# Attention loop of an early-fusion block: value rows spread by transfers, one second norm, softmax scaling two units behind

## The chip, the cores and the metric

The kernel runs on one core of a Trainium2 chip. A core has a matrix engine (TensorE, PE in the profile, with its weight loads as PEld), three engines for elementwise work (VectorE, DVE; ScalarE, ACT; GpSimd, POOL) and SyncE (SP), which here only starts DMA transfers. Every engine works through its own instructions in order and waits on semaphores for the others. The metric is device time in microseconds: the kernel before took 1351.06 us, the median of 3 runs (1350.53 to 1357.54).

## The reference

32 images of 3x224x224 are cut into 14x14 patches of 16x16 and projected to 128 features; 77 text tokens are appended, so that an image has N = 273 tokens of 128 features. Then a block of attention with mixed heads and a routed feed-forward network follow. The part that the change touches:

```
h  = concat(patches @ w + b, txt)                       # 273 x 128
q, k, v = split(layernorm(h) @ w_qkv.T + b_qkv)         # 8 heads of 16
logits  = einsum('bhij,gh->bgij', rope(q) rope(k).T / 4, w_pre)
attn    = einsum('bhij,gh->bgij', softmax(logits), w_post)
h  = h + einsum('bhij,bhjd->bhid', attn, v) @ w_out.T + b_out
x  = layernorm(h)                                       # second norm
xn = layernorm(x) * ln_g + ln_b                         # the network's own norm, of x
# top 2 of 8 experts by xn @ Wg, each 128 -> 512 -> gelu -> 128; h = h + layernorm(x + combined)
```

So the second norm is a norm of a norm. The kernel folds w_pre into eight scaled copies of q and w_post into the values.

## The kernel before, in words

Three stages follow each other: a loop over the 32 images (attention, routing, rows scattered to HBM by expert), then 76 tiles of 256 routed rows through the experts, then the sums and the last norm. The change is in the first stage, except for one load.

The loop runs in steps, one per image, written out by hand for each engine: in step i, nine **units** u = 0..8 each take two of the 18 blocks of scores of image i (a block is 32 query tokens for 4 heads, 128 rows by 273 keys). Other images' work is laid between: projections of image i+1, tokens of i+2, the weighted products of i-1, the second norm of i-2, the routing of i-3. The functions `step` of the engines list what stands in which unit, and nothing else sets the order; loops of two steps are on the chip, the first eight and the last seven steps are written out.

One unit of softmax passes through the engines so:

- PE `scores(u)` (L1133): two products into one of two pairs of PSUM banks; waits for the exponentials of unit u-2, which read that pair.
- DVE `row_max(u)` (L832), then ACT `exps(u)` (L635): two exponentials with row sums, into `E`, a ring of EB = 3 buffers.
- DVE `row_sums(u)` (L827): the reciprocal of the sums, first in DVE's unit u+1, after a wait for `exps(u)`.
- ACT `scaled(u)` (L644): rows times the reciprocal, first in ACT's unit u+1, ahead of `exps(u+1)`.
- DVE `turn(u)` (L844): 32x32 transposes into `turned`, in unit u+2.
- PE `weighted` (L1150): products of `turned` with `VP`, the values times w_post, two per unit, summed in one bank over 18; `attn_out` (ACT, L653) copies the sum, `proj` (PE, L1161) projects it.

The values: `normedT` (ACT, L659) copies the transposed norm of an image four times over, so that `vproj` (PE, L1115) gets each block of 32 tokens on four groups of 32 partitions: 9 products in three thirds of PSUM bank MC; `values` (DVE, L820) multiplies each third by w_post for both head groups (128x768). The second norm: POOL's `norm2` and `kept2` (L470 to L488) work out both norms' factors, ACT's `normed2` (L675) writes y2, `xhat` (L685) scales y2 into the rows to be scattered. The rotary embedding: DVE `rope_mul` (L810, L812), two transfers by SP that swap the halves (L344), POOL `rope_add_q` and `rope_add_k` (L454, L461), ACT `q_scale` (L625): four of image i in units 0 to 3, four of image i+1 in units 5 to 8.

Of the kernel before, what the change touches and what calls it, by code (L numbers as in the profile page):

```python
# [25 lines left out]
B, C, IMG, P16 = 32, 3, 224, 16  # L26
HP = IMG // P16
TXT, D, NH, DH = 77, 128, 8, 16
NE, FH = 8, 512
# [3 lines left out]
NT = 3  # L33
# [10 lines left out]
EB = 3  # L44
# [39 lines left out]
def early_fusion_kernel(nc, x, txt, w_tok, w_qkv, small_in, w1, b2, w2, rope, tail, tiota,  # L84
# [5 lines left out]
    with ctx:  # L90
# [26 lines left out]
        b2c = sb("b2c", [128, NE * D])  # L117
# [21 lines left out]
        xnT = sb("xnT", [D, NB, HR, KB])  # L139
# [12 lines left out]
        E = sb("E", [128, EB, 2, NPAD])  # L152
        bvs = sb("bvs", [D, 2])
# [4 lines left out]
        nr2 = sb("nr2", [R, 2, NT])  # L158
        kept = sb("kept", [R, B, 2, NT])
        nm2 = sb("nm2", [R, NT])  # L160
        tv2 = sb("tv2", [R, 3, NT])
        rr2 = sb("rr2", [R, NT])
        y2 = sb("y2", [R, NT, D])
# [48 lines left out]
        def parts(buf, count, size, at=0):  # L212
# [20 lines left out]
        names = """tok_weights qkv_weights small_weights w1_loaded w2_loaded setup_gpsimd w1_hi bv_sum bv_cols bv_ps bout_sb  # L233
            weights_rounded b1_ps b1_kept x0 x1 txt_loaded kept_h swap_q swap_k
            tok_ps xnT_ps q_ps k_ps v_ps h0 bn1 bn2 bn3 stats1 stats2 stats3 rstd1 rstd1_steps xn xnT_sb hb sin_q sin_k
            rope_q rope_k q_sb k_sb q_scaled vp scores_ps max exp recip probs probsT av_ps attn_sb proj_ps h1
            rstd2 kept_norm rstd2_steps y2 xhat x2T_ps x2T_sb gate_ps gate_sb top8 logit_gap gap_exp choice_steps masks both
# [80 lines left out]
        def _(sp):  # L318
# [26 lines left out]

            def step(i, par):
                if here(i - 2):
# [12 lines left out]


            sp.wait_ge(S["w2_loaded"], 64)
# [49 lines left out]
        def _(pool):  # L412
            g_ = nc.gpsimd
            g_.memset(H0[:], 0.0).then_inc(S["setup_gpsimd"], 1)
            g_.memset(E[:], 0.0).then_inc(S["setup_gpsimd"], 1)
            g_.memset(oT[:], 0.0).then_inc(S["setup_gpsimd"], 1)
            g_.memset(mhalf[:], -0.5)
# [45 lines left out]
            def norm2(b):  # L463
# [6 lines left out]
                g_.tensor_tensor(tv2[:, 0], mv2[:, :, 1], epsT[:], ALU.add).then_inc(st, 1)  # L470
                pool.wait_ge(st, 6 * b + 1)
                g_.tensor_tensor(nr2[:, 0], tv2[:, 0], mhalf[:], ALU.pow).then_inc(st, 1)
                pool.wait_ge(st, 6 * b + 2)
                g_.tensor_tensor(nm2[:], mv2[:, :, 0], nr2[:, 0], ALU.mult)
                g_.tensor_tensor(tv2[:, 1], mv2[:, :, 1], nr2[:, 0], ALU.mult).then_inc(st, 1)
                pool.wait_ge(st, 6 * b + 3)
                g_.tensor_tensor(nr2[:, 1], nm2[:], mone[:], ALU.mult).then_inc(S["rstd2"], 1)

            def kept2(b):

                st = S["rstd2_steps"]
                g_.tensor_tensor(tv2[:, 2], tv2[:, 1], nr2[:, 0], ALU.mult).then_inc(st, 1)
                pool.wait_ge(st, 6 * b + 4)
                g_.tensor_tensor(tv2[:, 0], tv2[:, 2], epsT[:], ALU.add).then_inc(st, 1)
                pool.wait_ge(st, 6 * b + 5)
                g_.tensor_tensor(rr2[:], tv2[:, 0], mhalf[:], ALU.pow).then_inc(st, 1)
                pool.wait_ge(S["rstd2"], b + 1)
                g_.tensor_tensor(kept[:, bass.ds(b, 1)].rearrange("p a n t -> p (a n) t"), nr2[:],  # L488
                                 one3[:].unsqueeze(1).broadcast_to([R, 2, NT]), ALU.mult).then_inc(S["kept_norm"], 1)
# [46 lines left out]
            def scatter(j, par, k):  # L536

                if k == 0:
# [3 lines left out]
                for t in range(NT):  # L542
# [7 lines left out]
            def step(i, par):  # L550
                for u in range(NU):
                    if u == 1 and here(i - 3):
                        shares(i - 3)
                        both_masks(i - 3)
                        routed_columns(i - 3, 1 - par)
# [6 lines left out]
                    if u == 3 and here(i - 2):  # L562
                        kept2(i - 2)
# [821 lines left out]
```

## Time and profile before

| | us | 
|---|---|
| median of 3 runs | 1351.06 |
| the profiled execution's own time | 1348.94 |
| its span, first to last instruction | 1347.0 |
| PE busy over the span | 1165.0 (86%) |
| ACT busy | 999.3 (74%) |
| DVE busy | 985.2 (73%) |
| POOL busy | 782.7 (58%) |
| first scores at | 28.77 |

Busy time is the union of an engine's instructions; a matmul's end is modelled, so PE's share is an upper value. The shares are means over three stages with different limits. The loop of images takes the stretch from about 29 to 909 us, and in it the share of each engine is steady. The rows of waits name who waited, for whom, and how long in total; an engine's wait costs time only where that engine or one that waits for it sets the end.

### The profile page before, as it was taken

What the parts mean: (1) busy time and instruction counts of PE and PEld (TensorE: products, weight loads), DVE (VectorE), ACT (ScalarE), POOL (GpSimd) and SP (SyncE); (2) the same over time, 40 slices, a digit from 0 to 9 for tenths busy, and PEclk for the clock granted to TensorE, in tenths of its full rate; (3) what the DMA queues carried; (4) which work ended last, traced back from release to release, by engine and by line L of the source; (5) the groups of instructions that cost most, each with busy time, mean ns of one, the idle gap of its engine ahead of it and who ended that gap; (6) DMA issues with size and microseconds to landing.
All of it is one profiled execution on the core that took longest, in us unless ns stands there. A gap on an engine that the chain in (4) does not pass through costs nothing.

```text
span 1347.0 us, 29403 instructions
## 1 busy us (share of the span) xinstructions
PE 1165.0 (86%) x7082; PEld 984.4 (73%) x7083; DVE 985.2 (73%) x3131; ACT 999.3 (74%) x2880; POOL 782.7 (58%) x1585
## 2 busy tenths in 40 slices
PE   5888999899989999899989999984499999997774
PEld 4777777777777777777777777763499999995321
DVE  3778788888888888878888888863466666664665
ACT  1588888888888888888888888883255555553776
POOL 2113655665566665665566565667466666665766
PEclk8899999999999999999999999987699999998998
DMA  7111211112111211112111211100322222222663
GB/s 274 29 35 40 60 52 50 47 49 63 46 51 47 64 45 47 47 48 62 46 51 47 64 47 32 30 22 28 87 82 76 81 77 80 81 82 78 185 183 108
DMA packets 79436, 91.72 MB, mean 68 GB/s; under 512 B 13252, under 2 KB 69695, under 8 KB 78994
## 3 DMA queue, kind: packets, MB, share of 16 engines
q1 hardware_dynamic: 67504, 66.48, 17.4%
q0 software_dynamic: 11008, 19.06, 4.6%
q10 hardware_dynamic: 866, 5.55, 1.1%
q8 instruction: 20, 0.33, 0.1%
q14 instruction: 38, 0.31, 0.1%
HBM read 51.94 MB, written 30.64 MB: 61 GB/s over the span
## 4 chain that ended last, share of the span: by engine, by line
PE 49%; DVE 24%; issue 11%; ACT 8%; POOL 6%; DMA 2%; DVEq 1%; SPq 0%; ACTq 0%; POOLq 0%
PE PS L1133 10%; PE PS L1281 10%; PE PS L1150 7%; DVE turned L844 6%; PE PS L1082 6%; DVE bst L774 3%; PE PS L1268 3%; PE PS L1269 3%; PE PS L1270 3%; DVE nmax L832 2%; DVE VP L820 2%; ACT E L635 2%; PE PS L1115 2%; ACT qs L625 2%; PE PS L1256 1%
## 5 line engine op out<-in xcount | busy, mean ns | idle before, releaser
L1133 PE MATMUL PS<-kT,qs 128*128 128x273 f32 x1152 | 324.0, 404 | 58.7 <-ACT qs L625 54.2
L644 ACT ACTIVATE E<-E,rsum 128x273 f32<-128x273 f32 x576 | 269.0, 515 | 106.8 <-DVE rsum L827 106.6
L1150 PE MATMUL PS<-turned,VP 128*128 128x273 f32 x1152 | 315.8, 397 | 8.4 <-ACT oT L653 3.0
L1133 PEld LDWEIGHTS PS<-kT,qs 128*128 128x128 f32 x1152 | 206.5, 192 | 98.1 <-issue 49.3
L635 ACT ACTIVATE E<-PS,nmax 128x273 f32<-128x273 f32 x576 | 270.0, 473 | 5.0 <-DVE nmax L832 4.6
L1150 PEld LDWEIGHTS PS<-turned,VP 128*128 128x128 f32 x1152 | 217.1, 191 | 65.3 <-DVE VP L820 11.2
L832 DVE TENSOR_REDUCE nmax<-PS 128x2 f32<-128x546 f32 x288 | 206.2, 716 | 25.7 <-PE PS L1133 23.4
L544 POOL DMA_INDIRECT dram_routed<-xr,slu x192 | 190.8, 994 | 55.4 <-issue 55.4
L844 DVE STREAM_TRANSPOSE turned<-E 128x576 f32<-128x576 f32 x288 | 221.4, 769 | 0.0
L585 POOL DMA_INDIRECT dram_results<-arena,du x152 | 156.7, 1031 | 63.3 <-issue 62.3
L1281 PE MATMUL PS<-w2s,VP 128*128 x1216 | 147.7, 275 | 0.0
L734 ACT ACTIVATE VP<-PS,b1f 128x256 f32<-128x256 f32 x304 | 119.2, 474 | 33.8 <-PE PS L1270 33.8
L1281 PEld LDWEIGHTS PS<-w2s,VP 128*128 128x128 f32 x1216 | 142.2, 192 | 0.0
L625 ACT ACTIVATE qs<-qT,small 128x288 f32<-128x288 f32 x256 | 132.9, 521 | 8.7 <-POOL qT L454 8.7
L820 DVE TENSOR_TENSOR VP<-PS,small 128x768 f32<-128x768 f32 x96 | 91.3, 951 | 28.9 <-PE PS L1115 28.9
L635 ACT ACTIVATION_READ_ACCUMULATOR E<-PS,nmax 128x1 f32 x576 | 111.1, 193 | 0.0
L827 DVE RECIPROCAL rsum<-esum 128x2 f32<-128x2 f32 x288 | 44.5, 155 | 89.9 <-ACT E L635 89.7
L1082 PEld LDWEIGHTS PS<-wtok,arena 128*98 128x98 f32 x768 | 97.9, 171 | 12.0 <-issue 1.3
L725 ACT CAST rounded<-PS 128x256 fp32r<-128x256 f32 x76 | 28.3, 372 | 104.4 <-PE PS L1256 104.4
L1082 PE MATMUL PS<-wtok,arena 128*98 128x128 f32 x768 | 102.8, 280 | 0.3 <-DVE rc L812 0.2
L1268 PE MATMUL PS<-rounded 128*128 128x256 f32 x304 | 92.9, 305 | 0.2 <-issue 0.2
L495 POOL TENSOR_TENSOR ed<-ed,one 98x3 f32<-98x3 f32 x32 | 6.2, 193 | 143.8 <-ACT ed L690 143.8
(156 smaller groups left out, 2159.6 us busy)
## 6 DMA issues: line engine op xcount, KB each, us to landing
arena<-in_x SPq DMA_DIRECT2D x32, 588.0 KB, 3.8
arena<-dram_routed SPq DMA_DIRECT2D x76, 144.0 KB, 2.4
swapped<-rsn SPq DMA_DIRECT2D x128, 72.0 KB, 2.0
turned<-dram_results SPq DMA_DIRECT2D x32, 196.0 KB
dram_h<-H SPq DMA_DIRECT2D x32, 147.0 KB
w1hl<-dram_h SPq DMA_DIRECT2D x32, 147.0 KB
out<-VP SPq DMA_DIRECT2D x32, 98.0 KB
dram_routed<-xr,slu POOLq DMA_INDIRECT x192, 2.4
```

What stands on the lines that cost most here:

```text
L544: g_.indirect_dma_start(out=routed, out_offset=bass.IndirectOffsetOnAxis(ap=slu[0:rows, par, k, t:t + 1], axis=0), in_=xr[0:rows, par, t, ...
L585: g_.indirect_dma_start(out=results.rearrange("n (k d) -> (n k) d", k=2), out_offset=bass.IndirectOffsetOnAxis(ap=du[:, u, h, :], axis=0), ...
L625: nc.scalar.activation(qs[:, g // HR, :, g % HR, :], qT[:].rearrange("p (b n) -> p b n", b=NB), ACT.Copy, scale=wpre[:, g:g + 1]).then_inc ...
L635: nc.scalar.activation(E[:, u % EB, t, 0:N], PS[:, 2 * ((par + u) % 2) + t, 0:N], ACT.Exp, bias=nmax[:, u, t:t + 1], accum_out=esum[:, u, ...
L644: last = nc.scalar.activation(rows, rows, ACT.Copy, scale=rsum[:, u, t:t + 1])
L832: v.tensor_reduce(nmax[:, u], PS[:, b0:b0 + 2, 0:N], AX.X, ALU.max, negate=True).then_inc(S["max"], 1)
L844: v.transpose(to, E[:, u % EB]).then_inc(S["probsT"], 1)
L1082: last = mm(PS[0:R, MA, t * D:(t + 1) * D], xt[:, p, q, t * R:(t + 1) * R], wtok[:, q, :], start=(q == 0), stop=(q == QP - 1))
L1133: last = mm(PS[:, 2 * ((par + u) % 2) + t, 0:N], qs[:, g, block].rearrange("p a n -> p (a n)"), kT[:, par, 0:N], start=True, stop=True)
L1150: last = mm(PS[:, ACC, 0:N], VP[:, par, m // NB, m % NB, :], TA[:, par, m // NB, m % NB, 0:N], start=(m == 0), stop=(m == 2 * NB - 1))
L1268: mm(o, whi[:, cols], xhi[:, u % 2], start=True, stop=False)
L1281: last = mm(o, GT[:, u % 2, c, h * 128:(h + 1) * 128], w2s[:, bass.ds(e * FH + c * D, D)], start=(c == 0), stop=(c == FC - 1))
```

## The change

- **Scaling two units behind.** `scaled(u)` stands in ACT's unit u+2, `turn(u)` in DVE's unit u+3, the ring `E` has 6 buffers. On DVE `row_max` and `turn` now stand ahead of `row_sums`.
- **Values.** `normedT` copies once (128x288). `vproj` makes three products of 96 tokens; `kept_values` (ACT) copies their 96x384 result to `vsb`; SP's `spread_values` issues 12 transfers, each of 32 partitions by 3 blocks by 128, from `vsb` to the four partition groups of `spread`. From there DVE multiplies head group 0 (`values_low`, 128x384 and 128x768) and POOL head group 1 (`values_high`, three times 128x384).
- **Second norm.** One power of six columns on POOL gives both norms' factors; `xhat` on ACT goes from H1 to the scattered rows in one pass; y2 is gone.
- **Order.** PE's `weighted` stands last in each unit, shifted by one unit; `xn_T`, `queries`, `keys`, `tok`, `x2T_`, `gate`, `rank` and `proj` move by one to two units, as do `q_scale`, `xhat`, `x2_T`, `attn_out`, `gap_exp` on ACT, `rope_mul(1)`, `token_stats`, `top`, `experts` on DVE, `shares`, `rope_add_k`, `scatter` on POOL.
- **One load.** b2, the experts' second bias, shares the memory of `spread` and is loaded by SP after the loop instead of by ACT at the start.

On ACT, in the loop, two units before (L644 is `scaled`, L625 `q_scale`, L635 `exps`, L659 `normedT`):

```order
L644 ACTIVATE E<-E,rsum 128x273 [waits recip]
L644 ACTIVATE E<-E,rsum 128x273
L625 ACTIVATE qs<-qT,small 128x9x32 [waits scores_ps,q_sb]
L629 REGISTER_ALU
L633 REGISTER_ALU [waits max]
L635 ACTIVATE E,esum<-PS,nmax 128x273 [waits probsT]
L635 ACTIVATE E,esum<-PS,nmax 128x273
L656 REGISTER_ALU
L658 REGISTER_ALU [waits xnT_ps]
L659 COPY xnT<-PS 128x1152 [waits v_ps]
```

and on DVE the softmax part of a unit before (L827 `row_sums`, L832 `row_max`, L844 `turn`):

```order
L827 RECIPROCAL rsum<-esum 128x2 [waits exp]
L830 REGISTER_ALU
L832 TENSOR_REDUCE nmax<-PS 128x2 [waits scores_ps]
L844 STREAM_TRANSPOSE turned<-E 128x2x9x32 [waits av_ps,probs]
```

The same part on DVE now, with the start of the next (L854 `row_max`, L866 `turn`, L849 `row_sums`, L832 and L834 `rope_mul`):

```order
L854 TENSOR_REDUCE nmax<-PS 128x2 [waits scores_ps]
L866 STREAM_TRANSPOSE turned<-E 128x2x9x32 [waits av_ps,probs]
L848 REGISTER_ALU
L849 RECIPROCAL rsum<-esum 128x2 [waits exp]
L829 REGISTER_ALU
L831 REGISTER_ALU [waits q_ps]
L832 SCALAR_TENSOR_TENSOR rsn<-PS,small,cosT 128x288 [waits q_sb]
L834 SCALAR_TENSOR_TENSOR rc<-PS,small,cosT 128x288
L852 REGISTER_ALU
L854 TENSOR_REDUCE nmax<-PS 128x2 [waits scores_ps]
```

The reciprocal that waits for the exponentials moved behind the maximum that the exponentials of the next unit wait for, and the scaling that waits for the reciprocal stands a unit later.

On SP, one step before in the loop (L350 stores H1, L344 swaps the rotary halves of q, then of k, L332 and L324 load):

```order
L350 ISA [waits h1]
L350 DMA dram_h<-H 98x384
L344 DMA swapped<-rsn 64x288 [waits sin_q]
L344 DMA swapped<-rsn 64x288
L332 ISA [waits hb,xn]
L332 DMA H<-in_txt 77x128
L344 DMA swapped<-rsn 64x288 [waits sin_k]
L344 DMA swapped<-rsn 64x288
L324 ISA [waits tok_ps]
L324 DMA arena<-in_x 128x1176
```

and now (L355 is the spread, L364, L346, L334 and L326 the rest in the same order):

```order
L355 DMA spread<-vsb 32x3x128 [waits vp_high,vp_low,v_sb]
L355 DMA spread<-vsb 32x3x128 x11
L364 ISA [waits h1]
L364 DMA dram_h<-H 98x384
L346 DMA swapped<-rsn 64x288 [waits sin_q]
L346 DMA swapped<-rsn 64x288
L334 ISA [waits hb,xn]
L334 DMA H<-in_txt 77x128
L346 DMA swapped<-rsn 64x288 [waits sin_k]
L346 DMA swapped<-rsn 64x288
```

Twelve transfers now stand ahead of the swap of q on the one queue.

The core of the diff:

```diff
-EB = 3
+EB = 6
...
+            def spread_values(j):
+                sp.wait_ge(S["v_sb"], j + 1)
+                sp.wait_ge(S["vp_low"], j + 1)
+                sp.wait_ge(S["vp_high"], j + 1)
+                for n in range(VT):
+                    for a in range(HR):
+                        sp.dma_start(vrep[a * KB:(a + 1) * KB].rearrange("p (r n) d -> p r n d", n=VT)[:, :, n],
+                                     vsb[n * KB:(n + 1) * KB]).then_inc(S["swap_v"], 16)
...
+                g_.tensor_tensor(nm2[:], mv2[:, :, 0], mone[:], ALU.mult)
+                g_.tensor_tensor(tv2[:, 0], mv2[:, :, 1], epsT[:], ALU.add)
+                g_.tensor_scalar(tv2[:, 1], mv2[:, :, 1], 1.0 + EPS, EPS * EPS, ALU.mult, ALU.add).then_inc(st, 1)
+                pool.wait_ge(st, 2 * b + 1)
+                g_.tensor_tensor(nr2[:, 0:2], tv2[:], mhalf[:].unsqueeze(1).broadcast_to([R, 2, NT]), ALU.pow
...
+            def values_high(b, par, r):
+                pool.wait_ge(S["swap_v"], 16 * VT * HR * (b + 1))
+                if not below(b, 2):
+                    pool.wait_ge(S["av_ps"], NU * (b - 1))
+                done = g_.tensor_tensor(VP[:, par, 1, 3 * r:3 * r + 3], vrep[:, 3 * r:3 * r + 3],
+                                        wpost[:, 1].unsqueeze(1).broadcast_to([128, 3, D]), ALU.mult)
...
-                nc.scalar.copy(xnT[:], PS[:, MA, 0:NPAD].rearrange("p (b n) -> p b n", b=NB).unsqueeze(2).broadcast_to(
-                    [D, NB, HR, KB])).then_inc(S["xnT_sb"], 1)
+                nc.scalar.copy(xnT[:], PS[:, MA, 0:NPAD]).then_inc(S["xnT_sb"], 1)
+            def kept_values(b):
+                act.wait_ge(S["v_ps"], b + 1)
...
+                nc.scalar.copy(vsb[:], PS[0:VT * KB, MC, 0:3 * D].rearrange("p (r d) -> p r d", r=3)
...
-            def normed2(j):
...
-                    last = nc.scalar.activation(xr[:, par, t, 0:D], y2[:, t, :], ACT.Copy, scale=rr2[:, t:t + 1])
+                    last = nc.scalar.activation(xr[:, par, t, 0:D], H1[:, t, :], ACT.Identity, bias=nr2[:, 3, t:t + 1],
+                                                scale=nr2[:, 1, t:t + 1])
...
-                    j, before = done_before(i, u, 1)
+                    j, before = done_before(i, u, 2)
                     if here(j):
-                        scaled(j, before)
...
+            def values_low(b, par, first, last):
+                dve.wait_ge(S["swap_v"], 16 * VT * HR * (b + 1))
...
+                done = v.tensor_tensor(VP[:, par, 0, first:last], vrep[:, first:last],
+                                       wpost[:, 0].unsqueeze(1).broadcast_to([128, last - first, D]), ALU.mult)
...
-                for n in range(3):
-                    last = mm(PS[:, MC, n * D:(n + 1) * D], xnT[:, 3 * r + n].rearrange("p a n -> p (a n)"),
+                for r in range(3):
+                    last = mm(PS[0:VT * KB, MC, r * D:(r + 1) * D], xnT[:, r * VT * KB:(r + 1) * VT * KB],
                               wqkv[:, 2 * D:3 * D], start=True, stop=True)
...
-                    if u in (4, 5, 6) and here(i + 2):
-                        tok(i + 2, par, u - 4)
+                    if u in (3, 4, 5) and here(i + 2):
+                        tok(i + 2, par, u - 3)
...
+                    if u == 7 and here(i + 1):
+                        vproj(i + 1)
+                    if u == 8 and here(i):
+                        weighted(i, par, 0)
+                    if u < 8 and here(i - 1):
+                        weighted(i - 1, 1 - par, u + 1)
+                    if u == 8 and here(i - 1):
+                        proj(i - 1)
```

## Rows read from the trace of the kernel before

**Rows 1.** PE's first scores of unit 4 in two steps running (start, duration).

```profile
403.97 1.18 PE L1133 MATMUL PS<-kT,qs 128*128 128x273 f32 x4 [1.36 <-ACT qs L625]
...
431.46 1.18 PE L1133 MATMUL PS<-kT,qs 128*128 128x273 f32 x4 [1.46 <-ACT qs L625]
```

**Rows 2.** Busy time by engine, 400 to 500 us (length; busy and count; clock; DMA share).

```profile
400.00:500.00 100.00, 91.37 (x517) 76.53 (x517) 82.23 (x243) 88.19 (x265) 62.81 (x143) 1.00 0.18 53
```

**Rows 3.** Waits between 100 and 850 us (total, times, longest).

```profile
POOL ed L495 <- ACT ed L690: 127.9, 27, 8.4
...
ACT E L644 <- DVE rsum L827: 82.0, 136, 1.0
DVE rsum L827 <- ACT E L635: 71.6, 83, 1.5
PE PS L1133 <- ACT qs L625: 46.5, 50, 1.8
POOL dram_routed L544 <- issue: 45.3, 157, 2.2
```

**Rows 4.** Groups of instructions by line, whole run (busy, mean ns of one).

```profile
L820 DVE TENSOR_TENSOR VP<-PS,small 128x768 f32<-128x768 f32 x96 | 91.3, 951 | 28.9 <-PE PS L1115 28.9
...
L1115 PE MATMUL PS<-wqkv,xnT 128*128 128x128 f32 x576 | 80.0, 275 | 1.1 <-DVE VP L820 1.1
...
L675 ACT ACTIVATE y<-H,nr 98x128 f32<-98x128 f32 x96 | 40.4, 484 | 17.7 <-POOL nr L477 15.7
...
L659 ACT COPY xnT<-PS 128x1152 f32<-128x1152 f32 x32 | 35.4, 1105 | 4.9 <-PE PS L1092 4.9
...
L685 ACT ACTIVATE xr<-y,rr 98x128 f32<-98x128 f32 x96 | 31.5, 391 | 5.4 <-POOL rr L486 3.1
...
L446 POOL TENSOR_TENSOR HB<-H,small 98x384 f32<-98x384 f32 x32 | 32.0, 1001 | 1.3
...
L472 POOL TENSOR_TENSOR nr<-tv,mhalf 98x3 f32<-98x3 f32 x32 | 28.2, 880 | 2.5
...
L653 ACT COPY oT<-PS 128x273 f32<-128x273 f32 x32 | 12.1, 379 | 0.0
```

**Rows 5.** The chain that ended last: spacing of PE's groups in one step (start, length).

```profile
407.44 0.92 PE PS L1133 x4
408.36 0.92 PE PS L1150 x4
409.28 0.87 PE PS L1082 x8
...
412.87 0.67 PE PS L1115 x6
```

**Rows 6.** DVE in the timeline of one step, units 7, 8 and 0 (start, duration).

```profile
416.11 0.38 DVE L788 TENSOR_TENSOR H<-PS,small 98x256 f32<-98x256 f32 x1
...
417.60 0.13 DVE L827 RECIPROCAL rsum<-esum 128x2 f32<-128x2 f32 x1
...
418.97 0.85 DVE L799 TENSOR_SCALAR xn<-H,mv,rs 98x128 f32<-98x128 f32 x3
...
419.74 0.95 DVE L820 TENSOR_TENSOR VP<-PS,small 128x768 f32<-128x768 f32 x1
...
420.69 0.15 DVE L827 RECIPROCAL rsum<-esum 128x2 f32<-128x2 f32 x1
...
422.08 0.11 DVE L865 COPY hold<-gl 98x1 f32<-98x1 f32 x1
```

**Rows 7.** DVE in the timeline, end of unit 0.

```profile
423.63 0.16 DVE L827 RECIPROCAL rsum<-esum 128x2 f32<-128x2 f32 x1
```

**Rows 8.** SP's transfers in one step (start, duration).

```profile
401.11 1.12 SPq L344 DMA_DIRECT2D swapped<-rsn  x2
```

**Rows 9.** SP, nine transfers issued in a row after the loop.

```profile
950.59 4.92 SPq L367 DMA_DIRECT2D dram_routed<-tailt  x9
```

**Rows 10.** DMA issues, 400 to 456 us (count, KB each, median us to landing).

```profile
swapped<-rsn SPq DMA_DIRECT2D x9, 72.0 KB, 2.0
```

More of the change, by code:

```diff
@@ L541, in scatter @@
                     carry_wait(par)
-                for t in range(NT):
+                for k, t in [divmod(n, NT) for n in range(first, first + count)]:
                     rows = R if t < 2 else TXT
@@ L668, in x2_T, with xhat @@
                                      ).then_inc(S["x2T_sb"], 1)
-            def normed2(j):
+            def xhat(j, par):
                 act.wait_ge(S["rstd2"], j + 1)
-                if not below(j, 1):
-                    act.wait_ge(S["xhat"], j)
-                for t in range(NT):
-                    last = nc.scalar.activation(y2[:, t, :], H1[:, t, :], ACT.Identity, bias=nr2[:, 1, t:t + 1],
-                                                scale=nr2[:, 0, t:t + 1])
-                last.then_inc(S["y2"], 1)
-            def xhat(j, par):
-                act.wait_ge(S["y2"], j + 1)
-                act.wait_ge(S["rstd2_steps"], 6 * j + 6)
                 if not below(j, 2):
@@ L916, in step @@
                 for u in range(NU):
+                    if here(i):
+                        row_max(i, par, u)
+                    j, before = done_before(i, u, 3)
+                    if here(j):
+                        turn(j, par if u >= 3 else 1 - par, before)
                     j, before = done_before(i, u, 1)
@@ L919, in step @@
                         row_sums(j, before)
-                    if here(i):
-                        row_max(i, par, u)
-                    j, before = done_before(i, u, 2)
-                    if here(j):
-                        turn(j, par if u >= 2 else 1 - par, before)
-                    if u == 0 and here(i - 3):
-                        top(i - 3)
-                        experts(i - 3)
                     if u == 1 and here(i - 2):
@@ L931, in step @@
                         rope_mul(i + 1, 0)
-                    if u == 2 and here(i):
-                        values(i, par, 2)
+                    if u == 3 and here(i + 1):
+                        rope_mul(i + 1, 1)
                     if u == 3 and here(i - 3):
@@ L940, in step @@
                         v.tensor_tensor(b1f[:], PS[:, ACC, 0:NE * FC], b1c[:], ALU.add).then_inc(S["b1_kept"], 1)
[L941 to L945 removed]
+                    if u == 4 and here(i):
+                        values_low(i, par, 0, 3)
+                    if u == 5 and here(i):
+                        values_low(i, par, 3, NB)
+                    if u == 6 and here(i + 2):
                         token_stats(i + 2, par)
+                    if u == 7 and here(i - 2):
+                        logits(i - 2)
+                        top(i - 2)
                     if u == 8 and here(i + 2):
                         normed(i + 2, par)
[L949 to L950 removed]
                     if u == 8 and here(i - 2):
[L952 removed]
+                        experts(i - 2)
             steps(step)(dve)
```

193 lines of the change are left out of this document (88 added, 105 removed).

## The prediction

> **What bounds the kernel now.** First I looked for the stretch that the change touches: the loop of images, from the first scores to about 909 us. Two like groups of scores, one step apart, start at 403.97 and 431.46 us [rows 1], so a step takes 27.49 us, and 32 of them 880 us. All terms below are therefore per step.
>
> Then the busy time in a window inside the loop [rows 2]: of 100 us PE has 91.4, ACT 88.2, DVE 82.2, POOL 62.8. Times 27.49 that is 25.1, 24.2, 22.6 and 17.3 us per step. No engine fills the step: it is 2.4 us longer than PE's work and 3.3 us longer than ACT's. So the question is which wait keeps them apart, and the list of waits answers it [rows 3]. In 750 us, some 27 steps, ACT waits 82.0 us for `rsum`, 136 times: 3.0 us per step, nearly all of its idle time. DVE waits 71.6 us for ACT's exponentials before that same reciprocal, 2.7 us per step. This is one round trip: ACT ends `exps(u)`, DVE takes the reciprocal, ACT goes on with `scaled(u)`, and neither has anything else in hand. PE waits 46.5 us for ACT's `qs`, 1.7 us per step; rows 1 show it ahead of unit 4, whose scores need the eighth `q_scale`, a unit before. These are consequences of a late ACT and of an order in which work of one engine piles up.
>
> **The change part by part.**
>
> *Scaling two units behind.* `scaled(u-2)` now needs a reciprocal that DVE finished while ACT did `exps(u-1)`, so the round trip is off the path, and with six buffers no exponential waits for a transpose. On DVE the maximum no longer stands behind the reciprocal's wait. This frees up to 3.0 us on ACT. What is late next is then an engine's own work, so the floors matter.
>
> *ACT's floor.* `normedT` falls from 1.105 us for 1152 columns to about 0.40 for 288 (a copy of 273 takes 0.379): -0.7. y2 goes: 40.4 / 32 = 1.26. `xhat`, 31.5 / 32 = 0.98, becomes the kind that y2 was: +0.3. `kept_values` copies 384 columns: between 0.38 and 0.53, taken as 0.5 [rows 4]. In sum -1.2: 24.2 becomes 23.0.
>
> *PE's floor.* Of 18 passes per step for the values, 80.0 / 32 = 2.5 us busy [rows 4], six stay. In the chain six passes take 0.67 us [rows 5], so twelve save 1.34, or 1.67 by busy time: 25.1 becomes 23.4 to 23.8. The modelled ends overstate PE, so I take the lower.
>
> *DVE's floor.* Three products of 768 columns at 0.951 go, 2.85 us [rows 4]; two stay at 384 and 768 columns, 0.5 and 0.95. In sum -1.4: 21.2. That the inputs now come from SBUF is not in the trace; I take the same price.
>
> *POOL's floor.* Added are three products of 128x384, each 1.0 by `HB`, which has as many columns [rows 4]: +3.0. Two powers of three columns at 0.88 become one of six: between once 0.88 and twice, so 0 to -0.9. 17.3 becomes 19.4 to 20.3, plus 45.3 / 27 = 1.7 us of issue gaps between the scatters [rows 3]: 21 to 22. It has waited 4.7 us per step for `ed` alone [rows 3], and that room is what hides the 3.0; without it, they would be paid in full.
>
> *SP and the spread.* Twelve transfers stand ahead of H1's store and the swap of q. Two swaps take 1.12 us [rows 8] and nine in a row 4.92 [rows 9], so 0.55 each: 6.6 us from `kept_values` in ACT's unit 8, then 2.0 to landing [rows 10]. That is over in unit 3 (a unit is about 2.7 us), and `values_low` stands in units 4 and 5. The swap of q follows DVE's unit 2, so it is held up by 1 us at most, and `q_scale(i+1)` begins only in unit 5. Cost nothing, covered by two units of slack. As a bound from below, an issue at 0.35 per transfer changes nothing either; the bound from above is the last rival.
>
> *Order.* Floors hold only if an engine's work is spread evenly, for PE can run two units ahead of ACT at most (two pairs of banks). So I cut the new step into thirds. PE: scores and weighted are 0.92 each per unit, and units 3 to 5 also hold 3 x 0.87 of tokens and a transpose [rows 5]: 3 x 1.84 + 2.61 + 0.3 (the transpose's three passes, at half of the row of six) = 8.4. DVE, units 6 to 8: reciprocal, maximum and transpose take 422.08 - 420.69 = 1.39 per unit, `token_stats` 417.60 - 416.11 = 1.49, the norm 419.74 - 418.97 = 0.77 [rows 6], the top two and the experts 423.63 - 422.08 = 1.55 [rows 6, 7]; 4.17 + 3.81 = 8.0, with the gate's copy 8.1. Units 0 to 2: ACT's third of 23.0, 7.7. In sum 24.2 us. I add 0.4 for the hand-overs between engines, a choice: 24.6.
>
> *Edges.* One unit more of depth at the end of the loop, against one pass less in its last norms: nothing. b2 is loaded behind the last store of H1, and its first reader is an expert tile after the table; nothing.
>
> *Sum.* 27.49 - 24.6 = 2.9 us per step; over 31 steps (the first is held by the loads and the setup) 90 us. From 1348.9, the profiled execution's own time, 1259; the median of the runs is 2.1 us above it, so **1261 us**.
>
> **A rule of the skill.** `HB` on POOL took 1.00 us [rows 4] beside DVE's work, whose large products have one input in PSUM. The Trainium skill (GPSIMD Engine Reference, Key points) says that POOL shares its SBUF interfaces with VectorE and contends with instructions that have two SBUF inputs, which `values_low` now is. If each held the other up for all of its 1.45 us, POOL's floor would be near 23.5, still under 24.6; rival B is what more than that would make. No row shows such a pair in the loop.
>
> **The rivals.**
>
> *A, the engines pack fully.* The floors alone set the step: 23.4 by PE. For it: clock at 1.00 and waits that are mostly the one round trip. Against: the thirds. 4.1 x 31 = 127: 1224 us.
>
> *B, POOL becomes the bound.* Its 21 to 22 us run in order, and its waits don't all go: norm1 still waits for DVE's unit 6, and behind it stand a product, four scatters and the next step's shares and second norm, which `xhat` in ACT's unit 3 needs. If the old wait of 4.7 us stays, POOL needs 21.6 + 4.7 = 26.3. For it: 127.9 us of waiting. Against: the wait is for ACT's `ed`, which now comes in unit 8. 1.2 x 31 = 37: 1314 us.
>
> *C, the wait only moves.* The round trip goes, but PE or DVE was as late anyway, since PE's own work leaves just 2.4 us of the step, and the copy of the products' sum, now in ACT's unit 8, is waited for by `weighted` and `proj` ahead of the next scores. Then the step stays at 27.3 to 27.6: 1351 us.
>
> *D, slower: the spread on SP's queue.* One chain runs in every step: `kept_values` (unit 8), twelve issues, H1's store and the swap of q (0.55 + 1.1, and 2.0 to landing), POOL's addition of 288 columns (three quarters of `HB`'s 1.0), `q_scale` in unit 5, then ACT's units 5 to 8, four ninths of 24.6 or 10.9 us. With t per transfer it is 12 t + 15.3 us. At 0.55 it is 21.9 and hidden; it sets the step from t = 0.78, and from t = 1.02 the kernel is slower than before. At t = 1.2 the step is 29.7: 2.2 x 31 = 68, 1419 us. For it: the sources are 32 partitions only, and nothing like that is in the trace. Against: the issue took 0.55 for 64 partitions and for 128 alike [rows 8, 9]. The Trainium skill (DMA: Bandwidth & Descriptors, Rules for kernel authors) says that transfers under 64 KB are mostly overhead, and these have 48; the swaps have 72 and the row shows that overhead overlapped.
>
> **How the numbers follow.** The forecast, steps of 24.0 to 25.3 us, 1239 to 1285: 0.50. A: 0.13. B, 1285 to 1335: 0.17. C: 0.08. D: 0.12. The range takes A's price and most of B: 1222 to 1330, which leaves out D, C and the ends of A and B, some 0.2. The forecast's own range is 1239 to 1285. About 0.5% is what a measurement of this kernel can tell from no change; faster by more is the forecast, A and B: 0.80; within it C: 0.08; slower D: 0.12.
>
> **What would show it.** In the profile after: scores of the same unit 24 to 25 us apart; ACT's wait for `rsum` gone from the list of waits, DVE's for the exponentials small; ACT's busy share of the loop near 94%; 12 passes fewer per step on PE; spread transfers 0.5 to 0.6 us apart; `q_scale` not waiting for POOL. B shows as waits of `xhat` or DVE's norm for POOL, with POOL busy near 80%; C as waits of the same size on PE, for `oT` or `xnT`; D as ACT waiting for `qT` with SP still issuing. Wrong would be the forecast if the step is above 25.3 us with no engine above 93%.

## The result, and the profile after

The changed kernel takes 1246.11 us, the median of 4 runs (1245.22 to 1248.24), against 1350.8 us, the median of 4 runs of the kernel before: a ratio of 0.922 (95% interval 0.918 to 0.926), 104.7 us less. 1261 us was forecast, in a range of 1222 to 1330.

First, where the time went. The profiled execution spans 1244.3 us, 102.7 less than before. The scores of the first image and of the last unit of the last image bound the loop; before, in PE's timeline (start, duration):

```profile
28.77 3.63 PE L1133 MATMUL PS<-kT,qs 128*128 128x273 f32 x8 [2.14 <-ACT qs L625]
```

```profile
908.06 1.08 PE L1133 MATMUL PS<-kT,qs 128*128 128x273 f32 x4
```

and after:

```profile
27.26 1.36 PE L1151 MATMUL PS<-kT,qs 128*128 128x273 f32 x4 [3.35 <-ACT qs L646]
```

```profile
805.56 1.19 PE L1151 MATMUL PS<-kT,qs 128*128 128x273 f32 x4 [0.23 <-ACT E L656]
```

The stretch between the two was 879.3 us and is 778.3 us: 101.0 of the 102.7 us. Another 1.5 us come from the earlier start, and what follows the loop is as long as it was (438.9 and 438.7 us). A step now takes 24.3 us (778.3 / 32) and took 27.5 (879.3 / 32). Busy time of the whole run (us, share, count), from the page of the changed kernel:

```profile
PE 1114.7 (90%) x6698; PEld 923.6 (74%) x6699; DVE 937.3 (75%) x3099; ACT 950.1 (76%) x2816; POOL 867.3 (70%) x1585
```

and in a window of the loop, the same columns as in [rows 2]:

```profile
400.00:500.00 100.00, 96.78 (x530) 78.43 (x529) 87.73 (x281) 92.52 (x288) 79.67 (x152) 1.00 0.32 83
```

All but POOL do less work in the run, and every one is busier in the loop: PE 96.8 of 100 us, ACT 92.5, DVE 87.7, POOL 79.7. Times 24.3 that is 23.5, 22.5, 21.3 and 19.4 us per step. The waits between 100 and 800 us, some 28 steps, answer to [rows 3]:

```profile
DVE nmax L854 <- PE PS L1151: 67.5, 142, 1.1
ACT E L656 <- DVE nmax L854: 46.7, 91, 1.1
...
POOL rs L452 <- DVE mv L801: 40.4, 28, 4.2
...
PE PS L1121 <- ACT xnT L680: 12.0, 28, 0.7
...
PE PS L1169 <- ACT oT L674: 9.3, 29, 1.3
...
POOL ed L515 <- ACT ed L708: 1.2, 1, 1.2
```

The two lines of `rsum` are gone, POOL's wait for `ed` is 1.2 us instead of 127.9, and PE no longer waits for `qs`. What is left for ACT and DVE is the maximum: DVE waits for PE's scores, ACT for DVE's maximum. On PE two small waits stand, for `xnT` and for `oT`. The chain that ended last, one step of it (start, length; a line that stands for the pieces in between is left out):

```profile
401.62 0.75 PE PS L1121 x2
...
405.96 0.92 PE PS L1151 x4
...
414.43 0.93 PE PS L1151 x4
...
416.03 0.77 DVE turned L866
...
423.95 0.74 DVE nmax L854
...
425.83 0.30 ACT xnT L680
426.18 0.75 PE PS L1121 x2
```

From 401.62 to 414.43 + 0.93 = 415.36 us it is PE's work without a break of over 0.1 us, from the queries in unit 1 to the scores of unit 6; from there to 423.95 + 0.74 = 424.69 it is DVE's, with `token_stats`, `top`, the norm and the experts; then ACT's exponentials and its copy `xnT` hand back to PE at 426.18, 24.56 us later.

### The profile page after: what moved, and what is told of

The parts are those of the page before. It is cut to its first block, busy times and chain, and to the rows that moved or that the text cites. A ratio compares the mean times of both kernels' runs of the same rounds, so it can differ in the third digit from the quotient of the medians.

```text
span 1244.3 us, 28860 instructions
## 1 busy us (share of the span) xinstructions
PE 1114.7 (90%) x6698; PEld 923.6 (74%) x6699; DVE 937.3 (75%) x3099; ACT 950.1 (76%) x2816; POOL 867.3 (70%) x1585
## 4 chain that ended last, share of the span: by engine, by line
PE 56%; DVE 22%; issue 8%; POOL 6%; ACT 5%; DMA 2%; DVEq 1%; SPq 0%; POOLq 0%; ACTq 0%
PE PS L1169 11%; PE PS L1151 11%; PE PS L1296 11%; PE PS L1103 6%; DVE turned L866 6%; DVE nmax L854 4%; PE PS L1283 3%; PE PS L1285 3%; PE PS L1284 3%; DVE bst L796 3%; PE PS L1121 2%; DVE xn L821 2%; POOL dram_routed L564 2%; ACT E L656 2%; PE PS L1271 1%
## 5 line engine op out<-in xcount | busy, mean ns | idle before, releaser
L1169 PE MATMUL PS<-turned,VP 128*128 128x273 f32 x1152 | 321.6, 402 | 11.4 <-ACT oT L674 11.0
L656 ACT ACTIVATE E<-PS,nmax 128x273 f32<-128x273 f32 x576 | 276.0, 487 | 68.2 <-DVE nmax L854 63.5
L1151 PE MATMUL PS<-kT,qs 128*128 128x273 f32 x1152 | 315.0, 396 | 8.4 <-ACT E L656 5.0
L854 DVE TENSOR_REDUCE nmax<-PS 128x2 f32<-128x546 f32 x288 | 206.6, 717 | 87.3 <-PE PS L1151 83.3
L1151 PEld LDWEIGHTS PS<-kT,qs 128*128 128x128 f32 x1152 | 217.3, 191 | 53.3 <-ACT E L656 6.1
L1169 PEld LDWEIGHTS PS<-turned,VP 128*128 128x128 f32 x1152 | 200.2, 191 | 52.1 <-issue 18.8
L866 DVE STREAM_TRANSPOSE turned<-E 128x576 f32<-128x576 f32 x288 | 221.1, 768 | 0.0
L646 ACT ACTIVATE qs<-qT,small 128x288 f32<-128x288 f32 x256 | 128.6, 530 | 8.2 <-POOL qT L471 8.2
L656 ACT ACTIVATION_READ_ACCUMULATOR E<-PS,nmax 128x1 f32 x576 | 115.9, 201 | 0.0
L1103 PEld LDWEIGHTS PS<-wtok,arena 128*98 128x98 f32 x768 | 93.9, 169 | 15.4 <-issue 8.7
L506 POOL TENSOR_TENSOR VP<-spread,small 128x384 f32<-128x384 f32 x96 | 96.2, 1003 | 1.1
L1283 PE MATMUL PS<-rounded 128*128 128x256 f32 x304 | 93.0, 306 | 0.2 <-issue 0.2
L1285 PE MATMUL PS<-rounded 128*128 128x256 f32 x304 | 86.1, 283 | 0.0
L1284 PE MATMUL PS<-rounded 128*128 128x256 f32 x304 | 86.1, 283 | 0.0
```

What stands on the lines that cost most here:

```text
L646: nc.scalar.activation(qs[:, g // HR, :, g % HR, :], qT[:].rearrange("p (b n) -> p b n", b=NB), ACT.Copy, scale=wpre[:, g:g + 1]).then_inc ...
L656: nc.scalar.activation(E[:, (par * NU + u) % EB, t, 0:N], PS[:, 2 * ((par + u) % 2) + t, 0:N], ACT.Exp, bias=nmax[:, u, t:t + 1], accum_ou ...
L854: v.tensor_reduce(nmax[:, u], PS[:, b0:b0 + 2, 0:N], AX.X, ALU.max, negate=True).then_inc(S["max"], 1)
L866: v.transpose(to, E[:, (par * NU + u) % EB]).then_inc(S["probsT"], 1)
L1103: last = mm(PS[0:R, MA, t * D:(t + 1) * D], xt[:, p, q, t * R:(t + 1) * R], wtok[:, q, :], start=(q == 0), stop=(q == QP - 1))
L1151: last = mm(PS[:, 2 * ((par + u) % 2) + t, 0:N], qs[:, g, block].rearrange("p a n -> p (a n)"), kT[:, par, 0:N], start=True, stop=True)
```

## Experiments

All ratios are to the kernel before, from runs on the same chip (1348.7 to 1350.8 us on the chips used), and a difference of two kernels is that of their medians. The quoted text in each experiment is what was expected before it ran.

**The softmax lag alone undone.** In the changed kernel, scaling is one unit behind again, the transposes two, and the reciprocal stands ahead of the maximum:

```diff
-                    j, before = done_before(i, u, 2)
+                    j, before = done_before(i, u, 1)
                     if here(j):
-                        scaled(j, par if u >= 2 else 1 - par, before)
+                        scaled(j, par if u >= 1 else 1 - par, before)
```

> The changed kernel with only the softmax order put back: scaling one unit behind, transposes two, the reciprocal first in DVE's unit (the ring of six buffers stays). Theory 'round trip': the wait of ACT for the reciprocal, 3.0 us per step before, comes back, and most of it costs: a step of 26.5 to 27, 1315 to 1335 us, with ACT waiting some 2.5 us per step for rsum. Rival 'order': the gain came from the evened order and the work taken out, and the lag is worth little: 1246 to 1265 us, with the wait for rsum there but covered.

1275.1 us, ratio 0.943 (0.938 to 0.949): 29 us slower than the changed kernel, 0.9 us per step. Neither range held it. The waits are back, nearly as large as before:

```profile
DVE rsum L849 <- ACT E L656: 76.7, 113, 1.0
ACT E L665 <- DVE rsum L849: 66.6, 194, 1.0
...
PE PS L1169 <- ACT oT L674: 35.3, 28, 1.6
```

66.6 us over 28 steps are 2.4 us per step of ACT, and the step grew by 0.9. ACT's 46.7 us for the maximum, 1.7 per step, are not among its waits any more: the round trip took their place, and the difference of the two is 0.7 us. On PE, the fullest engine, the wait for `oT`, the sum that ACT copies, rose from 9.3 to 35.3 us, 0.9 us per step: as much as the step grew.

**The softmax lag alone done.** In the kernel before, the lag and the ring of six, DVE's maximum and transposes ahead of the reciprocal, and the weighted products and the copy of their sum one unit later (the small buffers of the last stage lie in the memory of `swapped`, to make room):

```diff
-EB = 3
+EB = 6
...
-                    j, before = done_before(i, u, 1)
+                    j, before = done_before(i, u, 2)
...
-                    if u >= 7 and here(i):
-                        weighted(i, par, u - 7)
+                    if u == 8 and here(i):
+                        weighted(i, par, 0)
```

> The kernel before with only the softmax order changed: scaling two units behind, transposes three, ring of six, the weighted products and the copy of their sum one unit later, all else as before. Theory 'round trip and evenness both': ACT's wait for rsum goes, but the work stays uneven; the largest engine of each third of a step (DVE 9.0 in units 0 to 2 with top, experts, residual, values; ACT 8.5 in units 3 to 5; PE 8.6 in units 6 to 8) adds up to 26.0 us, so 1300 to 1315 us. Rival 'the lag is all': 24.5 us per step, 1255 us. Rival 'the lag is nothing': 1350 us.

1307.2 us, ratio 0.967 (0.961 to 0.973), inside the range of the first theory: 42 us less than before, 1.3 us per step. The wait for `rsum` is gone, and its place is taken by this:

```profile
DVE nmax L833 <- PE PS L1134: 61.2, 77, 1.3
ACT E L636 <- DVE nmax L833: 54.5, 93, 0.9
```

61.2 and 54.5 us, about 2 us per step each: DVE now waits for PE's scores and ACT for DVE's maximum. PE's own wait for `qs` fell from 46.5 to 21.3 us between 100 and 850 us and did not go, as it did in the changed kernel. So the round trip was real, but other waits stood behind it, and taking it away alone gives 1.3 of its 3.0 us.

**The values as before.** In the changed kernel, the norm is copied four times over, nine products and DVE's product from PSUM come back, in PE's units 4, 7 and 0 and DVE's units 5, 8 and 0, and the transfers and POOL's products go:

```diff
-                    if u == 7 and here(i + 1):
-                        vproj(i + 1)
+                    if u == 4 and here(i + 1):
+                        vproj(i + 1, 0)
+                    if u == 7 and here(i + 1):
+                        vproj(i + 1, 1)
...
-                    if u == 4 and here(i):
-                        values_low(i, par, 0, 3)
+                    if u == 0 and here(i):
+                        values(i, par, 2)
+                    if u == 5 and here(i + 1):
+                        values(i + 1, 1 - par, 0)
+                    if u == 8 and here(i + 1):
+                        values(i + 1, 1 - par, 1)
```

> The changed kernel with the values made as before: the norm copied four times over, nine products per image in three thirds (PE units 4, 7 and 0), DVE multiplying each third from PSUM (units 5, 8 and 0); no spread transfers, no copy of the values on ACT, no products on POOL. Softmax lag, second norm and all other order as changed. PE gets 12 passes more (1.34 us), DVE 1.4 us more, ACT 0.2 us more, POOL 3 us less per step. Theory 'PE is the bound now' (97% busy in the loop): the step grows by what PE gains, 1.3 to 1.5 us, 1287 to 1295 us. Rival 'the spread is a wash, the wait for it eats what it saves': 1240 to 1255 us. Rival 'DVE's heavy units decide': its third product stands in unit 8, 0.95 us, and a step grows by 0.5 to 0.9 us, 1262 to 1275 us.

1304.0 us, ratio 0.966 (0.965 to 0.968): 58 us slower than the changed kernel, 1.8 us per step, more than all theories had. The chain of its step shows why (start, length):

```profile
403.76 1.02 ACT xnT L654
...
413.95 0.69 PE PS L1105 x6
...
426.00 0.85 DVE VP L809
```

Not only PE's passes stand in the chain (0.69 us for the six of unit 4), but also the copy of 1152 columns at 1.02 us where the copy of 288 had 0.30, and DVE's product at 0.85 ahead of the norm. That is 0.69 + 0.72 + 0.85 = 2.3 us, of which 1.8 arrive. PE's wait for `xnT` grows with it, from 12.0 to 30.7 us:

```profile
PE PS L1090 <- ACT xnT L654: 30.7, 26, 1.5
```

**One more pass of ACT.** The three instructions that the fused second norm saved, put back ahead of `xhat`, their output unused:

```diff
+                for t in range(NT):
+                    nc.scalar.activation(y2[:, t, :], H1[:, t, :], ACT.Identity, bias=nr2[:, 2, t:t + 1],
+                                         scale=nr2[:, 0, t:t + 1])
```

> The changed kernel with a second pass of ACT over the rows of the second norm put back ahead of xhat (its output is not used): three instructions, 1.2 us of ACT per step in unit 3. It doubles the one cost that the fused norm took away on ACT. Theory 'PE is the bound, ACT has room': the transpose of xhat on PE waits 0.3 to 0.8 us longer and the rest is covered, 0 to 0.5 us per step, 1246 to 1262 us. Rival 'ACT's floor sets the step': 1.2 us per step, 1284 us.

1249.4 us, ratio 0.925 (0.923 to 0.927), the median of six runs (1246.98 to 1261.00): 3 us, within that scatter, so some 0.1 us per step at most for 1.2 us of work. ACT has room in unit 3; the fused norm's saving on ACT is worth little here.

**Twice as many transfers.** Each of the twelve cut in two halves of 64 columns:

```diff
-                        sp.dma_start(vrep[a * KB:(a + 1) * KB].rearrange("p (r n) d -> p r n d", n=VT)[:, :, n],
-                                     vsb[n * KB:(n + 1) * KB]).then_inc(S["swap_v"], 16)
+                        for c in range(2):
+                            cc = slice(c * D // 2, (c + 1) * D // 2)
+                            sp.dma_start(vrep[a * KB:(a + 1) * KB].rearrange("p (r n) d -> p r n d", n=VT)[:, :, n, cc],
+                                         vsb[n * KB:(n + 1) * KB, :, cc]).then_inc(S["swap_v"], 16)
```

> The changed kernel with each of the 12 spread transfers cut into two of half the columns: 24 per step, 24 KB each. Twelve took 7.77 us of SP in the changed kernel. Theory 'the queue is a chain with a known slack': 24 take 14 to 15.5 us, the swap of q comes 6 to 7 us later, q_scale in unit 5 waits for it, and the step is 24 transfers plus 15.2 us, 29 to 30.5 us: 1395 to 1445 us. Rival 'SP is off the path even then': 1246 us.

1430.0 us, ratio 1.058 (1.050 to 1.065): inside the range of the first theory, and slower than the kernel before. SP's timeline (start, duration) and the waits that follow from it:

```profile
420.99 15.45 SPq L357 DMA_DIRECT2D spread<-vsb  x24
...
437.10 1.17 SPq L346 DMA_DIRECT2D swapped<-rsn  x2
```

```profile
POOL qT L473 <- DMA swapped<-rsn: 145.4, 19, 8.3
ACT qs L648 <- POOL qT L473: 117.3, 23, 6.1
```

24 issues take 15.45 us, the swap of q follows behind them and H1's store, POOL's `qT` waits 145.4 us for it, and ACT's `qs` for that. So rival D's delay is there, and the step is as was worked out for it, 30.2 us (24 steps by ACT's copies of `xnT`, at 120.75 and 846.60); the twelve transfers stay under it. How it closes to the next spread is only in part as D had it. The chain that ended last shows two ways (start, length):

```profile
419.92 0.99 POOL VP L508
...
420.99 0.65 SPq L357
...
443.45 2.02 PE PS L1171 x4
```

The first step closes over POOL's third product, which the next spread waits for too, the second over PE and ACT's copy `vsb`. On this second way PE's clock is part of the price: PE had waited 3.78 us for `x2T`, its granted clock between 442.2 and 447.3 us was 0.50, the lower of its two levels (1.2 GHz), and four weighted products took 2.02 us there, against 0.94 in the same step at 448.53. Over the window from 400 to 500 us the clock was 0.91.

**The weighted products ahead in each unit.** The changed kernel with PE's two weighted products straight behind the scores, the other work last:

```diff
                     if here(i):
                         scores(i, par, u)
+                    if u == 8 and here(i):
+                        weighted(i, par, 0)
+                    if u < 8 and here(i - 1):
+                        weighted(i - 1, 1 - par, u + 1)
```

> The changed kernel with PE's weighted products straight behind the scores of each unit, ahead of the other work, as they stood before. Theory: the order inside a PE unit matters only where another engine waits for what stands last; tok, queries, keys and vproj come 0.92 us later, and the chain through xnT, queries and rope_mul gets that longer, while weighted no longer fills the waits for xnT and the sum's copy: 0.3 to 0.9 us per step, 1255 to 1275 us. Rival: PE is full either way and it is within 0.5% of the changed kernel, 1240 to 1252 us.

1230.6 us, ratio 0.911 (0.905 to 0.916): 15 us faster than the changed kernel. Both expectations missed, the first by its sign. This part of the change costs time. Its waits:

```profile
DVE nmax L854 <- PE PS L1151: 41.4, 68, 1.1
...
PE PS L1169 <- ACT oT L674: 9.9, 30, 1.4
...
POOL rs L452 <- DVE mv L801: 5.4, 7, 3.8
...
PE PS L1121 <- ACT xnT L680: 3.4, 11, 0.7
```

PE's wait for `xnT` falls from 12.0 to 3.4 us, DVE's for the scores from 67.5 to 41.4, POOL's `rs` from 40.4 to 5.4. To see whether `xnT` itself was the cause, one instruction of the changed kernel was moved, ACT's copy `xnT` from unit 1 to unit 0:

```diff
-                    if u == 1 and here(i + 1):
-                        normedT(i + 1)
...
+                    if u == 0 and here(i + 1):
+                        normedT(i + 1)
                     if here(i):
                         exps(i, par, u)
```

> The changed kernel with one instruction moved: ACT's copy of the transposed norm (xnT) from the start of unit 1 to unit 0, ahead of exps(0), where ACT idles for the maximum. Theory 'xnT': the kernel with the weighted products ahead is 15 us faster because they fill PE's wait for xnT (12.0 us in 28 steps, 0.43 us per step); then this move, which takes the same wait away in another way, gives 10 to 15 us too: 1231 to 1236 us. Rival 'something else in the order of PE's units': no gain, 1243 to 1250 us.

1243.7 us, ratio 0.926 (0.919 to 0.932): not to be told from the changed kernel, as the rival had it. The wait for `xnT` is gone, and another of the same size stands in its place:

```profile
PE PS L1103 <- DVE rc L834: 11.1, 27, 0.4
```

PE now waits 11.1 us for `rc`, DVE's rotary product of q, ahead of the tokens' products in unit 3. The queries come earlier, but DVE's product still stands in DVE's unit 2, behind its softmax work. So it was not this one wait. My reading, which the two runs support but do not single out: with the weighted products last, each piece of work that waits for another engine stands where it stops PE; ahead, they give each of those pieces 0.92 us more.

**What is left with the weighted products ahead.** Three moves, the first two each on that kernel, the third on top of the second:

```diff
-                    if u == 7 and here(i + 1):
+                    if u == 8 and here(i + 1):
                         vproj(i + 1)
```

> The kernel with the weighted products ahead in each unit (1230.64 us), and the values' products moved from PE's unit 7 to unit 8, between the scores and the weighted product that waits for the copy of the last sum. The wait for the copy was 9.9 us over 28 steps, 0.35 us per step. Theory: it is filled, and the step loses 0.3 us, 1218 to 1224 us. Rival: kept_values on ACT, in the same unit, comes to wait for the products instead, and the spread starts later: 1228 to 1240 us.

1229.1 us (ratio 0.913, 0.909 to 0.916): no difference from 1230.6. The wait for the copy was not filled, it is 9.2 us where it was 9.9.

```diff
-                    if u == 8 and here(i - 2):
-                        experts(i - 2)
+                    if u == 0 and here(i - 3):
+                        experts(i - 3)
```

> The kernel with the weighted products ahead in each unit (1230.64 us), and the three instructions of experts, 0.6 us of DVE, moved from unit 8 to unit 0 of the next step. In its chain DVE's turn, token_stats, turn, top, turn, norm, experts and maximum follow each other from unit 6 to unit 0. Theory 'DVE's heavy stretch sets a third of the step': the step loses 0.3 to 0.6 us, 1211 to 1222 us. Rival 'POOL's masks and PE's rank come to wait for it': no gain, 1229 to 1245 us.

1227.8 us (ratio 0.909, 0.906 to 0.912): between the two expectations, and no difference that can be told. The experts' work no longer stands in DVE's unit 8, and the chain of a step goes elsewhere (400 to 426 us):

```profile
by line: POOL dram_routed L564 26.8%; issue 21.6%; DMA swapped<-rsn 7.8%; POOL VP L506 7.8%; POOL cf L517 6.8%; POOL nr L491 5.2%; POOL HB L463 3.8%; POOL holdp L447 3.5%; POOL rs L454 3.4%; SPq L346 1.8%; POOL ed L515 1.6%; SPq L334 1.5%; 
```

POOL's scatters, products and powers, with the swap of k between them, make most of it up. 24 steps took 568.0 us by ACT's copies of `xnT` at 117.07 and 685.10, 23.7 us each, as in the kernel that it starts from (569.3 us). One thing grew, DVE's product of 768 columns for `values_low`: its mean is 1.56 us here, against 1.17 in the kernel that it starts from and 1.08 in the changed one. It and POOL's work now hold each other up (start, duration):

```profile
412.84 1.01 POOL L506 TENSOR_TENSOR VP<-spread,small 128x384 f32<-128x384 f32 x1
...
413.01 1.65 DVE L842 TENSOR_TENSOR VP<-spread,small 128x768 f32<-128x768 f32 x1
413.80 0.91 POOL L447 TENSOR_TENSOR holdp<-epsT 98x1 f32<-98x1 f32 x1
```

DVE's product starts inside POOL's and takes 1.65 us instead of some 0.93; POOL's one column starts inside DVE's and takes 0.91 us instead of 0.20. So two thirds of the 0.6 us that were moved out of DVE's unit 8 came back in its unit 5; whether this is why the move gave nothing, no run singles out. Next, POOL's power for the shares was replaced by a reciprocal on DVE:

```diff
+            def share(j):
+                dve.wait_ge(S["gap_exp"], j + 1)
+                v.tensor_scalar(ed1[:], ed[:], 1.0, None, ALU.add).then_inc(S["cf0"], 1)
...
+                v.reciprocal(cf[:, 0, :], ed1[:]).then_inc(S["cf0"], 1)
```

> The kernel with the weighted products ahead and the experts in unit 0 (1227.8 us), whose chain of waits runs through POOL from unit 8 to unit 5, and with POOL's power for the shares (0.88 us and an addition) replaced by an addition and a reciprocal on DVE, 0.3 us. Theory 'POOL is the bound there': the step loses 0.6 to 1.0 us, 1196 to 1210 us. Rival 'all engines are equally full': DVE's 0.3 us count as much, within 0.5% of 1227.8, 1222 to 1234 us.

1215.1 us, ratio 0.902 (0.899 to 0.906): 13 us less than the kernel it starts from by the medians (by the ends of the two intervals, between 0 and 18), between the two expectations. Not all of the 13 us are the loop's. The median of 1227.8 stands between executions at a granted clock of 0.969, with 1223.0 and 1223.9 us, and at 0.962 and 0.958, with 1231.7 and 1234.3; this kernel took 1214.9 to 1215.2 in three of its four, at 0.967 to 0.970, so at a like clock the gain is 8 to 9 us. Behind the last scores the traced executions differ by 4.9 us (439.9 and 435.0): the last scatter of the loop ends 44.7 us behind them instead of 48.1. 24 steps took 562.3 us by `xnT` (107.92 to 670.19), 0.2 us per step less, and DVE's product of 768 columns is back at 1.11 us. So less work on POOL shortened the step, by 0.2 us; what its power gave and what the collision with DVE are not told apart. The window of its loop:

```profile
400.00:500.00 100.00, 99.03 (x558) 83.40 (x557) 91.87 (x300) 96.19 (x298) 82.12 (x148) 1.00 0.33 86
```

PE is busy 99.0 of 100 us. The last version adds both earlier moves (`xnT` in unit 0, the values' products in unit 8):

> The kernel before this one in the list with two more moves: xnT copied in unit 0, and the values' products in PE's unit 8. Theory: with the weighted products ahead PE hardly waits for xnT any more, so these two bring 0 to 0.3 us per step: 1190 to 1208 us. Rival: they take room from where the masks and POOL's additions are due, and it is slower than the kernel before this one in the list.

1213.5 us, ratio 0.900 (0.897 to 0.902), hardly to be told from 1215.1, and outside both expectations. It is the fastest of all: 32.7 us under the changed kernel. Its step is 23.4 us ((776.37 - 27.33) / 32), rival A's, with PE busy 98.9 of 100: what remains is mostly PE's own work.

## Why the prediction came out as it did, point by point

**What bounds the kernel.** The reading held in the main: the round trip went from ACT. But ACT's idle time fell only from 3.3 to 1.8 us per step (24.3 - 22.5), as a wait of 46.7 us in 28 steps for the maximum came in its place, and the lag alone gave 1.3 us. That PE's waits for `qs` were consequences of a late ACT and of the order held too: with the lag alone they halved, with the new order they went.

**The floors.** Busy time per step came out at PE 23.5 (23.4 forecast), ACT 22.5 (23.0), DVE 21.3 (21.2), POOL 19.4 (19.4 to 20.3). The single prices, by line and shape in the changed kernel (busy, mean ns of one):

```profile
L506 POOL TENSOR_TENSOR VP<-spread,small 128x384 f32<-128x384 f32 x96 | 96.2, 1003 | 1.1
...
L491 POOL TENSOR_TENSOR nr<-tv,mhalf 98x6 f32<-98x6 f32 x32 | 43.2, 1350 | 2.7
L702 ACT ACTIVATE xr<-H,nr 98x128 f32<-98x128 f32 x96 | 40.7, 501 | 13.5 <-POOL nr L494 13.5
...
L842 DVE TENSOR_TENSOR VP<-spread,small 128x768 f32<-128x768 f32 x32 | 34.7, 1084 | 0.0
...
L842 DVE TENSOR_TENSOR VP<-spread,small 128x384 f32<-128x384 f32 x32 | 17.7, 553 | 0.0
```

`xnT` 0.395 us (0.40), `kept_values` 0.467 (0.5), `xhat` 40.7 / 32 = 1.27 (1.26), POOL's product 1.00 (1.0); DVE's two products are 1.08 + 0.55 = 1.64 us (1.45). The same price held in most steps, 0.93 us for 768 columns (at 414.05 us, for one); the mean is higher by three products of 2.25 to 2.50 us at 730.85, 756.13 and 801.54 us, with a whole product and two scatters of POOL beside each. The power of six columns took 1.35 us, between its bounds of 0.88 and 1.76.

**Order.** The sum over thirds gave 24.2 us, and the step is 24.3. That is partly luck. The thirds are not a floor, since the weighted products ahead in each unit, with the same work in each third, gave 23.7 ((784.70 - 27.38) / 32). And the chain after, though it goes through PE, then DVE, then ACT, does not go by thirds: PE's units 3 to 5 took 414.43 - 405.96 = 8.47 us in it (8.4 forecast), but PE holds it for 13.7 us, DVE for 9.3 and ACT for 1.5, where the sum had 8.4, 8.1 and 7.7. The term that was mis-sized is the allowance of 0.4 us for hand-overs, a choice and not a reading: it measured 0.1. The forecast's 24.6 us less the measured 24.32 are 0.28 us, over 31 steps 9 us; the step that was left out as held by the setup shrank as well, 3 us; the earlier start is 1.5; the 2.1 us added for the median over the profiled execution did not come back (1246.11 and 1246.23). Together that is about the 15 us between 1261 and 1246. Missed by this step altogether was what stands last in PE's unit: no sign was given to it, and it costs 15 us. The forecast's size was right with a loss inside it.

**Which part gave it.** The prediction summed floors and did not say how much each part is worth. Undone one by one, the values are worth 58 us, the lag 29, ACT's saved pass 3, and the weighted products' place -15. These don't add up, since the lag done alone gives 42: each part works on the same waits. The other moves of the order, and the power of six columns, were not undone by themselves.

**The spread.** 0.55 us per transfer was too low: the twelve took 7.77 us, 0.65 each. SP's timeline, and DVE's write that the swap waits for:

```profile
397.33 7.77 SPq L355 DMA_DIRECT2D spread<-vsb  x12
405.30 0.41 SPq L364 DMA_DIRECT2D dram_h<-H  x1
406.16 1.16 SPq L346 DMA_DIRECT2D swapped<-rsn  x2
```

```profile
405.64 0.49 DVE L832 SCALAR_TENSOR_TENSOR rsn<-PS,small,cosT 128x288 f32<-128x288 f32 x1
```

The swap is issued at 406.16, 0.03 us behind the end of DVE's product at 406.13. So the spread did not hold it up, as forecast, but with less room than thought: had the transfers taken some 0.4 us more (H1's store ends issuing at 405.30 + 0.41 = 405.71, and DVE's product ended at 406.13), the swap would have been later. The Trainium skill (DMA: Bandwidth & Descriptors, Rules for kernel authors) calls transfers under 64 KB mostly overhead, and the runs agree: 24 KB took 0.64 us of SP and 48 KB 0.65, so the count sets the price. The overhead was covered at twelve and not at 24.

**The rule on POOL.** What could not be read before is shown now, in the timeline of one step (start, duration):

```profile
411.05 0.54 DVE L842 TENSOR_TENSOR VP<-spread,small 128x384 f32<-128x384 f32 x1
411.11 0.54 POOL L447 TENSOR_TENSOR holdp<-epsT 98x1 f32<-98x1 f32 x1 [0.23 <-POOL sl L548]
...
413.46 0.20 POOL L447 TENSOR_TENSOR holdp<-epsT 98x1 f32<-98x1 f32 x1
```

An instruction of one column on POOL, 0.20 us by itself at 413.46, takes 0.54 us when it starts inside DVE's `values_low`, and ends within 0.1 us of it. The Trainium skill (GPSIMD Engine Reference, Key points) says that POOL contends with DVE instructions that have two SBUF inputs, and the trace agrees: POOL's small instruction ended only with DVE's. In this step it cost POOL 0.34 us, off the path. `values_high` kept its mean of 1.00 us; where a whole product of POOL lay beside DVE's, DVE's took longer, in the last steps here (2.25 to 2.50 us) and in most steps of the kernel with the experts in unit 0. For the changed kernel the price given, 1.45 us per step, was an upper end.

**The rivals.** A, with 1224 us, did not come: PE's busy 23.5 us are 0.8 short of the step. Its step came in the last two kernels, where the order was changed and POOL relieved; their time is some 10 us below A's, since A's sum took one step as unchanged and nothing from the loop's start and end. B did not come, as `ed` came earlier and POOL's wait for it went; POOL's work came to make up the chain at a shorter step, 23.7 us, without the wait that B rests on. C did not come. D's delay exists and sets the time at 24 transfers, though its chain closes partly over POOL and PE.

## What to carry to other kernels

A round trip between two engines inside a pipeline's unit is taken out by another unit of lag and more buffers, but first sum the work of each engine over thirds of the step: the largest of each third is an estimate of what is left (24.2 us for a step of 24.3 here), though no floor (23.7 in another order), and the chain need not go by it. Try the in-order queue both ways: here, ready work ahead of the work that waits for another engine gave 15 us over the other order. Taking one such wait away only showed the next one in its place. When work with two inputs in SBUF is put on DVE and on POOL, look in the timeline after each change of order whether the two have come to stand beside each other.

## What the runs showed of the hardware

A transfer's issue on SP cost 0.64 to 0.65 us for 32 partitions by three rows, at 256 or 512 bytes per row, where a pair of swaps took 1.12. POOL's power took 0.88 us for three columns and 1.35 for six, so 0.41 us would be fixed if the rest grows with the columns. Beside DVE's product of two SBUF inputs, POOL's instruction of one column took 0.54 us instead of 0.20 and ended with it; DVE's product of 768 columns took 1.65 us instead of 0.93 when it started 0.17 us behind POOL's product of 1.01 us. PE's granted clock was 0.50 after a wait of 3.78 us, and four products took 2.02 us instead of 0.94.
